# Two of eight heads' score rows brought by DMA instead of GpSimd, and the product with V regrouped into one block

### Which function is being tuned?

```python
def _layernorm(x, axis=-1, eps=1e-5):
    m = jnp.mean(x, axis=axis, keepdims=True)
    v = jnp.var(x, axis=axis, keepdims=True)
    return (x - m) / jnp.sqrt(v + eps)

# x: (16, 1024, 256) f32; adj: (16, 1024, 1024) f32, most entries 0
def _L0_gnn_ref(h, edge, adj_mask, W_q, W_k, W_v, W_e, W_o):   # H = 8 heads, HD = 32
    ...
    edge_bias = jnp.einsum('bij,h->bhij', edge, W_e[:, 0])
    scores = jnp.einsum('bhid,bhjd->bhij', q, k) / math.sqrt(HD) + edge_bias
    scores = jnp.where(adj_mask[:, None], scores, -jnp.inf)
    attn = jax.nn.softmax(scores, axis=-1)
    out = jnp.einsum('bhij,bhjd->bhid', attn, v)
    out = out.transpose(0, 2, 1, 3).reshape(b, n, D)
    return out @ W_o.T

def _L1_gnn_ref(x, adj, gamma, beta, W_self, W_neigh):
    ...
    d_out = jnp.sum(adj, axis=1)
    d_in = jnp.sum(adj, axis=2)
    ...
    neighbor = jnp.einsum('bij,bjf->bif', L, xn)    # L = I - scaled adj
    return jax.nn.softplus(xn @ W_self + neighbor @ W_neigh)

def _L2_gnn_ref(...):    # x + relu((adj @ h) @ W_rel + b_rel + h @ W_root), h = layer_norm(x)
def _L3_gnn_ref(...):    # relu(((1 + eps) * x + adj @ x) @ W1 + b1) @ W2 + b2

    x = _layernorm(x + _L0_gnn_ref(x, adj, adj, ...), axis=-1)
    x = _layernorm(x + _L1_gnn_ref(x, adj, ...), axis=-1)
    x = _layernorm(x + _L2_gnn_ref(x, adj, ...), axis=-1)
    x = _layernorm(x + _L3_gnn_ref(x, adj, ...), axis=-1)
```

### What does the change do?

GpSimd no longer copies the rows of heads 2 and 6. The sync engine issues one DMA of 512 KB (128 partitions of 4 KB) within SBUF for each of these rows, at an address that depends on the head's sign, so 256 such transfers in the whole program; it issues them in order with the stacking of q, whose second half is split into quarters around them, and with the stores and loads of the batch. `row` has seven slots in place of five, and one of the two `adj_sided` buffers has moved to memory of its own to make room. The product with V of four units is one block of 64 small products in one turn, placed between the scores and the transposes of that turn, one turn later than its first half stood; the turn in which its result is taken over (OUT_LAG) is the same as before. ScalarE's two row sums of adj for a tile, which followed each other in one turn of eight, are now in two turns, four apart. The arithmetic is the same.

```diff
--- before.py
+++ after.py
@@ -46,12 +46,15 @@
-    ROW_SLOTS = 5
+    ROW_SLOTS = 7
+    DMA_HEADS = (2, 6)
+    POOL_HEADS = H - len(DMA_HEADS)
     PT_SLOTS = 6
-    AV_STEPS = ((0, 4), (4, 8))
+    AV_STEPS = ((0, 8),)
     EARLY_ADJ = 3
     LAG = 2
-    OUT_LAG = LAG + G + len(AV_STEPS)
+    AV_LAG = LAG + G + 1
+    OUT_LAG = AV_LAG + len(AV_STEPS)
     TURNS = UNITS + LAG + EARLY_ADJ
     SCALE = float(HD) ** -0.5
     TERMS = 3
...
@@ -126,6 +129,9 @@
+        sided_at = place[0]
+        place[0] += 8 * KB
+
...
@@ -149,7 +155,7 @@
-        adj_sided = [at(f"adj_sided{i}", o, [P, 2 * N], F32) for i, o in enumerate((x0_at, m + 44 * KB))]
+        adj_sided = [at(f"adj_sided{i}", o, [P, 2 * N], F32) for i, o in enumerate((x0_at, sided_at))]
...
@@ -202,6 +208,10 @@
+        def pool_rows(n):
+
+            return n // H * POOL_HEADS + sum(h not in DMA_HEADS for h in range(n % H))
+
         def moves(who, k):
...
@@ -364,12 +376,26 @@
             def batch(b, v, has_next):
-                for pair in range(2, NP):
-
-                    sp.wait_ge(scores.sem, scores.at(b, 2 * H * (pair - 1)))
-                    stack_q(b, v, pair)
-
-                sp.wait_ge(bias_done.sem, bias_done.at(b, H * (NT - 1)))
+                for t in range(NT):
+                    sp.wait_ge(sided.sem, sided.at(b, 3 * t + 3))
+                    sp.sem_inc(sp_passed)
+                    for i, h in enumerate(DMA_HEADS):
+                        n = H * t + h
+                        if n >= ROW_SLOTS:
+                            sp.wait_ge(pT_ps.sem, pT_ps.at(b, 2 * (n - ROW_SLOTS) + 2))
+                        sp.sem_inc(sp_passed)
+                        sp.dma_start(row[:, n % ROW_SLOTS, :], adj_sided[t % 2][:, bass.ds(shift[i], N)])\
+                            .then_inc(row_in[i].sem, 16)
+                        if t in (2, 4):
+
+                            pair = t // 2 + 1
+                            sp.wait_ge(scores.sem, scores.at(b, 2 * H * (pair - 1)))
+                            stack_q(b, v, pair, (2 * i, 2 * i + 1))
+
+                sp.wait_ge(bias_done.sem, bias_done.at(b, POOL_HEADS * (NT - 1)))
+                sp.sem_inc(sp_passed)
+                sp.wait_ge(row_in[1].sem, row_in[1].at(b, 16 * (NT - 1)))
+                sp.sem_inc(sp_passed)
                 load_x(b)
...
@@ -408,6 +434,8 @@
             for pair in range(2):
                 stack_q(0, 0, pair)
+            sp.wait_ge(we_steps, 9)
+            shift = [nc.sync.value_load(side[0:1, h:h + 1], min_val=0, max_val=N) for h in DMA_HEADS]
...
@@ -470,7 +499,8 @@
-                    pool.wait_ge(bias_done.sem, bias_done.at(b, H * (t - 1)))
+                    pool.wait_ge(bias_done.sem, bias_done.at(b, POOL_HEADS * (t - 1)))
+                    pool.wait_ge(row_in[1].sem, row_in[1].at(b, 16 * (t - 1)))
                 pool.sem_inc(pool_passed)
                 nc.gpsimd.tensor_scalar(adj_sided[t % 2][:, N:2 * N], adj_n[v][:, t, :], 0.0, -MASKED, ALU.is_equal,
                                         ALU.mult).then_inc(sided.sem, 1)
...
@@ -490,12 +520,13 @@
-                    if n >= ROW_SLOTS:
-
-                        pool.wait_ge(pT_ps.sem, pT_ps.at(b, 2 * (n - ROW_SLOTS) + 2))
-                    pool.sem_inc(pool_passed)
-                    nc.gpsimd.tensor_copy(row[:, n % ROW_SLOTS, :], adj_sided[t % 2][:, bass.ds(shift[h], N)])\
-                        .then_inc(bias_done.sem, 1)
+                    if h not in DMA_HEADS:
+                        if n >= ROW_SLOTS:
+
+                            pool.wait_ge(pT_ps.sem, pT_ps.at(b, 2 * (n - ROW_SLOTS) + 2))
+                        pool.sem_inc(pool_passed)
+                        nc.gpsimd.tensor_copy(row[:, n % ROW_SLOTS, :], adj_sided[t % 2][:, bass.ds(shift[h], N)])\
+                            .then_inc(bias_done.sem, 1)
                     if h % 2 == 1 and h < H - 1 and t + 1 < NT:
...
@@ -609,16 +640,15 @@
                                 nc.scalar.activation(pT[:, u % PT_SLOTS, k % 2 * TPH:(k % 2 + 1) * TPH, :],
                                                      pT_bank(k).rearrange("p (j i) -> p j i", j=TPH), ACT.Copy)\
                                     .then_inc(pT_act.sem, 1)
-                    if n % H == H - 2 and n < UNITS:
-
-                        t = n // H
-                        if t % 2 == 0:
+                    if n % TPH == 2 and n < UNITS:
+
+                        t, half = n // H, n % H // TPH
+                        if t % 2 == 0 and half == 0:
                             act.wait_ge(adj_in[t // 2].sem, adj_in[t // 2].at(b, 16))
-                        for half in range(NH):
-                            if t >= 1 or half == 1:
-                                act.wait_ge(din_done.sem, din_done.at(b, NH * t + half))
-                            nc.scalar.activation(dropped, adj_n[v][:, t, half * HALF:(half + 1) * HALF], ACT.Copy,
-                                                 accum_out=d_part[:, 0, t, half:half + 1]).then_inc(din_done.sem, 1)
+                        if t >= 1 or half == 1:
+                            act.wait_ge(din_done.sem, din_done.at(b, NH * t + half))
+                        nc.scalar.activation(dropped, adj_n[v][:, t, half * HALF:(half + 1) * HALF], ACT.Copy,
+                                             accum_out=d_part[:, 0, t, half:half + 1]).then_inc(din_done.sem, 1)
                     if 0 <= n - UNITS - LAG < EARLY_ADJ:
                         adjT_high(n - UNITS - LAG)
                     if n >= OUT_LAG and (n - OUT_LAG) % G == 0 and (n - OUT_LAG) // G < GROUPS:
...
@@ -768,7 +798,11 @@
 
-                        dve.wait_ge(bias_done.sem, bias_done.at(b, n + 1))
+                        if n % H in DMA_HEADS:
+                            i = DMA_HEADS.index(n % H)
+                            dve.wait_ge(row_in[i].sem, row_in[i].at(b, 16 * (n // H + 1)))
+                        else:
+                            dve.wait_ge(bias_done.sem, bias_done.at(b, pool_rows(n + 1)))
...
@@ -1024,23 +1058,7 @@
-                    if LAG <= n < UNITS + LAG:
-                        u = n - LAG
-                        pe.wait_ge(probs.sem, probs.at(b, u + 1))
-                        for k in (2 * u, 2 * u + 1):
-
-                            if k >= 3 and moved_by("A", k - 3):
-                                pe.wait_ge(pT_act.sem, pT_act.at(b, moves("A", k - 2)))
-                            if k >= 3 and moved_by("D", k - 3):
-                                pe.wait_ge(pT_dve.sem, pT_dve.at(b, moves("D", k - 2)))
-                            for i in range(TPH):
-                                j = k % 2 * TPH + i
-                                last = nc.tensor.transpose(pT_bank(k)[:, i * P:(i + 1) * P],
-                                                           row[:, u % ROW_SLOTS, j * P:(j + 1) * P], ident)
-                            last.then_inc(pT_ps.sem, 1)
-                    if 0 <= n - UNITS - LAG < EARLY_ADJ:
-                        transpose_adj(n - UNITS - LAG)
-                    g, step = (n - LAG - G) // G, (n - LAG) % G
+                    g, step = (n - AV_LAG) // G, (n - AV_LAG) % G
                     if 0 <= g < GROUPS and step < len(AV_STEPS):
 
                         if step == 0:
@@ -1064,7 +1082,22 @@
                                                     row_inv[:, u:u + 1].to_broadcast([P, HD]), ident,
                                                     start=True, stop=True)
                         last.then_inc(av.sem, 1)
-
+                    if LAG <= n < UNITS + LAG:
+                        u = n - LAG
+                        pe.wait_ge(probs.sem, probs.at(b, u + 1))
+                        for k in (2 * u, 2 * u + 1):
+
+                            if k >= 3 and moved_by("A", k - 3):
+                                pe.wait_ge(pT_act.sem, pT_act.at(b, moves("A", k - 2)))
+                            if k >= 3 and moved_by("D", k - 3):
+                                pe.wait_ge(pT_dve.sem, pT_dve.at(b, moves("D", k - 2)))
+                            for i in range(TPH):
+                                j = k % 2 * TPH + i
+                                last = nc.tensor.transpose(pT_bank(k)[:, i * P:(i + 1) * P],
+                                                           row[:, u % ROW_SLOTS, j * P:(j + 1) * P], ident)
+                            last.then_inc(pT_ps.sem, 1)
...
```

More of the change, by code:

```diff
@@ L223, in gnn_stack_kernel @@
         dve_passed = sem("dve_passed")
+        sp_passed = sem("sp_passed")
         w1_hi_done = sem("w1_hi_done")
@@ L241, in gnn_stack_kernel @@
         v_dve = tally("v_dve", 2)
-        bias_done = tally("bias_done", UNITS)
+        bias_done = tally("bias_done", NT * POOL_HEADS)
+        row_in = [tally(f"row_in{i}", 16 * NT) for i in range(2)]
         sided = tally("sided", 3 * NT)
@@ L351, in stack_k, with stack_q @@
                             .then_inc(k_stacked.sem, 16)
-            def stack_q(b, v, pair):
```

(12 more changed lines are left out.)

### What did one profiled run look like?

How to read it: one execution, slowest core, us unless ns; L and a number is a source line. 1 busy time by engine, 2 the same in 40 slices (tenths; PEclk the granted TensorE clock), 3 DMA queues, 4 the chain that set the end, 5 groups by cost and what they waited for, 6 DMA issues and landing times.

```text
span 5175.5 us, 115859 instructions
## 1 busy us (share of the span) xinstructions
PE 4887.0 (94%) x43520; PEld 3969.6 (77%) x43520; DVE 3264.6 (63%) x6560; ACT 2766.9 (53%) x5634; POOL 2639.4 (51%) x2394
## 2 busy tenths in 40 slices
PE   7999999999999999999999999999999999999998
PEld 5777777877778777787777777777787777877777
DVE  5748467484764847658376583765838557385673
ACT  5728356283662826638265382753827547284471
POOL 6438174371843718447183471835618256292651
PEclk9999999999999999999999999999999999999999
DMA  4020030200302002021120201203011030110300
GB/s 115 20 78 22 9 91 18 78 22 15 85 18 78 22 22 78 18 78 30 30 62 18 82 27 39 54 18 84 24 43 50 18 84 24 51 48 10 84 16 9
DMA packets 165509, 229.47 MB, mean 44 GB/s; under 512 B 22576, under 2 KB 123696, under 8 KB 164912
## 3 DMA queue, kind: packets, MB, share of 16 engines
q1 hardware_dynamic: 164912, 221.61, 15.6%
HBM read 104.08 MB, written 16.78 MB: 23 GB/s over the span
## 4 chain that ended last, share of the span: by engine, by line
PE 75%; issue 11%; ACT 6%; DVE 4%; POOL 2%; DVEq 0%; ACTq 0%; POOLq 0%
PE psum L1038 12%; PE psum L1055 8%; PE psum L959 8%; PE psum L958 8%; PE psum L957 8%; PE psum L1019 6%; PE psum L1104 4%; PE psum L1193 4%; PE psum L977 4%; ACT row L599 2%; PE psum L985 2%; PE psum L965 2%; PE psum L1133 2%; PE psum L1119 2%; ACT xn L634 1%
## 5 line engine op out<-in xcount | busy, mean ns | idle before, releaser
L774 DVE CUSTOM_DVE_ANT_0 row<-psum,row,we_neg 128x1024 f32<-128x1024 f32 x1024 | 1303.4, 1275 | 275.1 <-issue 240.0
L599 ACT ACTIVATE row<-row,neg_max 128x1024 f32<-128x1024 f32 x1024 | 1175.3, 1148 | 263.6 <-DVE neg_max L774 245.3
L1038 PEld LDWEIGHTS psum<-ident,row 128*128 128x128 f32 x8192 | 955.3, 143 | 278.6 <-ACT row L599 144.5
L497 POOL COPY row<-adj_sided 128x1024 f32 x1024 | 1042.3, 1042 | 227.2 <-PE psum L1038 203.4
L1038 PE MATMUL psum<-ident,row 128*128 128x128 f32 x8192 | 1115.6, 280 | 39.9 <-ACT row L599 12.8
L441 POOL TENSOR_SCALAR var_e<-mv 128x4 f32<-128x4 f32 x128 | 24.9, 195 | 1653.9 <-DVE mv L812 1653.9
L1019 PE MATMUL psum<-ks,qs 96*128 96x512 f32 x2048 | 749.6, 449 | 60.6 <-DVE neg_max L774 38.6
L784 DVE COPY pT<-psum 128x512 f32<-128x512 f32 x1024 | 702.7, 686 | 36.7 <-PE psum L1038 36.2
L609 ACT ACTIVATE pT<-psum 128x512 f32<-128x512 f32 x1024 | 594.3, 580 | 74.7 <-PE psum L1038 72.3
L1055 PE MATMUL psum<-pT,v_sb 128*32 128x128 f32 x16384 | 553.4, 275 | 59.8 <-issue 58.6
L957 PE MATMUL psum<-z_lo,adjT_hi 128*128 128x256 f32 x2048 | 600.0, 293 | 0.0
(11 more groups left out here) (124 smaller groups left out, 7405.5 us busy)
## 6 DMA issues: line engine op xcount, KB each, us to landing
adj_n<-in_adj_dram SPq DMA_DIRECT2D x64, 1024.0 KB, 7.3
x<-in_x_dram SPq DMA_DIRECT2D x32, 1024.0 KB, 5.5
ks<-k_hi SPq DMA_DIRECT2D x256, 128.0 KB, 2.5
qs<-q_hi SPq DMA_DIRECT2D x512, 64.0 KB, 2.0
ks<-k_lo SPq DMA_DIRECT2D x128, 128.0 KB, 2.5
qs<-q_lo SPq DMA_DIRECT2D x256, 64.0 KB, 2.0
out_dram<-y_out SPq DMA_DIRECT2D x32, 512.0 KB, 3.7
w_raw<-in_L_gnn_W_dram SPq DMA_DIRECT2D x1, 512.0 KB, 9.4
```

What stands on the lines that cost most here:

```text
L497: nc.gpsimd.tensor_copy(row[:, n % ROW_SLOTS, :], adj_sided[t % 2][:, bass.ds(shift[h], N)])\
L599: nc.scalar.activation(row[:, u % ROW_SLOTS, :], row[:, u % ROW_SLOTS, :], ACT.Exp, scale=-1.0, bias=neg_max[:, u:u + 1], accum_out=row_su ...
L774: nc.vector.tensor_tensor_reduce(row[:, n % ROW_SLOTS, :], score_pair(n), row[:, n % ROW_SLOTS, :], we_neg[:, n % H:n % H + 1], 3e38, ALU. ...
L1038: last = nc.tensor.transpose(pT_bank(k)[:, i * P:(i + 1) * P], row[:, u % ROW_SLOTS, j * P:(j + 1) * P], ident)
```

### How long did it take before?

| what | value |
|---|---|
| time, median of 3 runs | 5165.23 us (5161.57 to 5166.37) |
| the profiled execution's own time | 5177.28 us |
| its span, mean granted clock | 5175.5 us, 0.974 |
| busy PE / PEld | 4887.0 us (94%) / 3969.6 us (77%) |
| busy DVE / ACT / POOL | 3264.6 (63%) / 2766.9 (53%) / 2639.4 us (51%) |
| PT moves from PSUM: L784 DVE, L609 ACT | x1024, mean 686 ns; x1024, mean 580 ns |
| exponential, L599 ACT | x1024, mean 1148 ns |
| `adj_sided` on POOL, once a tile: L475, L480, L485 | x128 each, mean 3646, 2379, 2381 ns |
| row sums of adj, L620 ACT (stretch 380 to 500 us) | x14, mean 625 ns |
| DMA of q into the stack, 64 KB | 2.0 us to landing |
| DMA of the output, 512 KB | 3.7 us to landing |
| DMA, all queues | 229.47 MB, 44 GB/s; q1 15.6% of 16 engines' span |

### Did it help?

| | before | after |
|---|---|---|
| time, median | 5165.8 us (5161.57 to 5173.74, 4 runs) | 5008.43 us (5003.02 to 5026.58, 4 runs) |
| ratio, 95% interval | 1 | 0.97 (0.9672 to 0.9727) |
| span of the profiled execution, mean granted clock | 5175.5 us, 0.974 | 5008.1 us, 0.98 |
| four turns of the attention, mean over the middle of batches 1 to 15 | 8.68 us | 8.02 us |
| attention, first to last score pass of VectorE, sum of 16 batches | 2161.3 us | 2015.0 us |

The last three lines are added up from the start times of VectorE's score instruction (L774 before, L808 after) in the timeline. The granted clock is the share of TensorE's full clock that it ran at. Of the 167.4 us by which the profiled spans differ, 146.2 us lie in the attention and 18.7 us between the attentions, at which the change does not aim.

A forecast was written before the change was run, and what follows sets the result against it. The prediction took GpSimd, in an attention stage with four nearly full engines, to set the pace before, and VectorE and TensorE together after. Sum: 5165 - 148 (attention) + 48 (batch starts) = 5065 us, range 5005 to 5130 us.

The forecast's parts named there:

- GpSimd's lateness set the pace before: Attention stage: GpSimd needs 16.7 us of the 17.4 us of eight turns; two copies fewer leave 14.6 us.
- the ring of slots: Attention stage: five row slots, round which GpSimd's lateness was said to pass; the change makes them seven.
- The new pace: Attention after the change: VectorE and TensorE together bound it, 8.1 us for four turns, 0.55 to 0.6 us less per group.
- VectorE's and TensorE's sums: Attention, work in four turns: VectorE 7.9 to 8.2 us, TensorE 7.8 us.
- the removal of TensorE's short waits: Attention: seven slots and one block of V remove TensorE's short waits; no separate size given.
- 3 us back at each batch start: Batch starts: first DMA row issued only behind the last output store, about 3 us lost in each of 16 batches, 48 us.
- The rival on the slower side: Attention: 2.2 us block starves VectorE and ScalarE, DMA rows late; four turns 8.8 us, about 5240 us; chance of slower 0.09.

### Why the prediction held in its number and failed in its reasons

**The main cause is the place of the product with V on TensorE, not the DMA rows.** Before, each half of it stood behind the transposes and so ahead of the next turn's scores, and VectorE, which needs the scores at once, sat idle for them: 13.8 us in the 125 us from 383 us on. The profile of the kernel before names nothing that ended these waits, but each long one ends 0.17 or 0.18 us after the scores do. With the block moved behind the transposes and all else of the change kept, the kernel took 5165.7 us, ratio 0.9995 to before. With the product in one block, a turn later and ahead of the transposes, and nothing else changed, it took 5054.47 us, 115.7 us less. Ahead of the transposes the block delays only work that ScalarE and VectorE need later, and while it runs VectorE does the score pass for which the scores were just made.

Waits of the kernel before (total, times, longest), from 383 to 508 us, and of the kernel with the block behind the transposes, in the same stretch:

```profile
DVE row L774 <- issue: 13.8, 24, 0.9
```

```profile
DVE row L808 <- PE psum L1053: 15.0, 13, 1.2
```

**Four turns are VectorE's own work plus its idle time.** VectorE is busy 110.26 us of 125 us before, which is 7.66 us in 8.68 us; in the changed kernel it is busy 94.28 us of 100 us, 7.56 us in 8.02 us. The idle time in four turns is 0.15 + 0.88 us before, 1.15 us with the block behind the transposes, 0.44 us in the changed kernel, and 0.3 us with V in two halves ahead of the transposes. The rest of about 7.6 us is the same in all of them. Such a sum holds for any engine; it is made for VectorE because its idle time ended on the instructions that were moved. Two stretches of the kernel before and one of the changed kernel, busy time of PE, PEld, DVE, ACT and POOL, then granted clock, DMA share and GB/s:

```profile
383.00:483.00 100.00, 96.34 (x1263) 77.09 (x1261) 88.32 (x161) 88.71 (x174) 95.46 (x65) 0.99 0.08 18
383.00:508.00 125.00, 120.36 (x1591) 96.22 (x1589) 110.26 (x201) 110.50 (x216) 110.94 (x78) 0.99 0.09 23
```

```profile
383.00:483.00 100.00, 98.31 (x1372) 81.65 (x1371) 94.28 (x174) 94.55 (x188) 87.41 (x57) 1.00 0.24 81
```

The Trainium skill (Perfetto Trace Analysis, Optimization Strategy) says to look for the gaps on the engine to be improved and to make what ends them start sooner; the 0.88 us gap and its end agree with that.

**Failed: that GpSimd's lateness set the pace before.** The prediction took 16.7 us of GpSimd's work in 17.4 us as a sign that GpSimd held up the ring of slots. With two heads' rows by DMA and seven slots, but V and the row sums where they were, the kernel took 5176.66 us, ratio 1.0016. The trace of the kernel before already said so: from 380 to 500 us GpSimd's copies had 8.7 us of idle time ahead of them, and 8.2 us of it ended on TensorE's transposes, so GpSimd waited for TensorE. In the same stretch VectorE had 13.9 us of idle time ahead of its score passes, and the prediction did not ask what ended it. The rows by DMA do bring something once the order is right: with them put back on GpSimd and the rest kept, the ratio is 0.9751 in place of 0.97, as GpSimd then becomes the limit late in each batch.

**The new pace: close in size, and partly by luck.** Forecast were 8.1 us for four turns, from VectorE's and TensorE's sums, and 148 us of gain in 256 groups. Measured were 8.02 us. But VectorE's own work was put at 7.9 to 8.2 us, with no wait, and was about 7.6 us with 0.44 us of waiting, two misses that cancel. The work is less than the sum of its parts because the copy starts before the score pass ahead of it has ended (in the kernel with the block behind the transposes at 454.40 us, against 453.20 + 1.27 us). It was luck too that the change held both moves: the one that the forecast leaned on, the DMA rows, brought nothing alone, and the block of V, to which it gave only the removal of TensorE's short waits, brought most of the gain.

**Failed in size: 3 us back at each batch start.** The sum took 48 us for it and let the row's transfer begin only after the store had landed. In batch 1 the sync engine issues the second store at 368.09 us and the first DMA row at 368.76 us, and VectorE starts on that row at 372.61 us, after 1.08 us of waiting. The store's 3.4 us to landing and the row's 3.0 us, one after the other, would have made it 374.5 us: the transfer waited for its issue, not for the landing of the one before. The Trainium skill (DMA: Bandwidth & Descriptors, Two DMAs through the same engine are not ordered) says that descriptors of one queue start in order but are pipelined, and the trace agrees. Over the whole program VectorE waited 17.5 us for DMA rows, in 10 places, 7.95 us of it in the first batch. There the row is issued behind all the stacking of q, at 62.48 us. With the DMA rows and slots alone, the attention of the first batch took 142.34 us in place of 134.80 us, and that of the other 15 took 135.22 us on the mean in place of 135.10 us, so all starts together cost about 9 us, most of it once. The forecast gained 148 - 48 = 100 us in the attention and measured were 146.2 us, its starts included; these 46 us are most of the 57 us by which the forecast of 5065 us was too high. The other 11 us lie outside the attention.

**Missing: the spread of ScalarE's row sums.** The prediction gave it no term. With both sums put back into one turn, and the rest of the change kept, the kernel took 5072.96 us in place of 5008.43 us, of which 38.7 us show in the attention of the profiled executions. The two sums hold ScalarE for 1.37 us ahead of an exponential, which is more than its slack once four turns take 8.0 us; every second group of four turns then takes 8.38 us. In the slower cycle of before the same burst had room: all groups take 8.68 us alike.

**The rival on the slower side** was that a block of 2.2 us ahead of the transposes leaves VectorE and ScalarE without blocks to move, giving 8.8 us. The wait is real, and it is 0.44 us in four turns, less than half of the 1.03 us that it replaces. With V in two halves, each ahead of its turn's transposes, it is 0.3 us, and that kernel took 4996.73 us; there TensorE is busy in all of 105 us and is the limit itself.

### What carries over to other kernels?

Where engines are pipelined over turns and all nearly full, the fullest is not the limit by that. From 383 to 483 us of the kernel before TensorE shows 96.34 us of busy time and GpSimd 95.46 us, yet taking a quarter of GpSimd's copies away brought nothing, and VectorE, whose idle time mattered, was busy 88.32 us, the least of the four. TensorE was not simply full either: its weight loads for the transposes waited 6.3 us for ScalarE's exponentials, these 7.1 us for VectorE's score pass, and VectorE for the scores.

```profile
PEld psum L1038 <- ACT row L599: 6.3, 12, 0.6
```

```profile
ACT row L599 <- DVE neg_max L774: 7.1, 27, 0.3
```

So follow the waits back, and look at what the engine that ends them did just before. If that was work with slack, put it behind the instruction that is waited for; here this turned 1.03 us of idle time in four turns into 0.44 us. After it, look again: a burst of 1.37 us on ScalarE and GpSimd's own work each cost about 0.4 us in eight turns then, which the old wait had hidden.

### What did the runs show of the hardware?

- A DMA of 512 KB within SBUF, 128 partitions of 4 KB, takes 3.0 us from issue to landing (median of 256; 2.9 to 5.9 us), and its issue takes the sync engine 0.52 us. The 134 MB more per launch that these move (363.70 against 229.47 MB) slowed neither VectorE's score pass (1272 ns against 1275 ns) nor ScalarE's exponential (1146 against 1148 ns).
- TensorE ran its products in the order of the program: in none of the timelines shown did scores overtake a product with V ahead of them, though VectorE sat idle for them, 0.88 us before and 1.15 us with the block behind the transposes. The Trainium skill (TensorE: Matmul & The Clock Gate, Step-by-step: what each phase is for) says the same: products keep the order of the program, and only weight loads are pulled ahead.
- The stages between the attentions differ from batch to batch by their granted clock. The same place of two batches, 60 us behind the start of the gap; busy time of the five engines, then granted clock, DMA share and GB/s, both of the changed kernel:

```profile
866.70:886.70 20.00, 16.90 (x101) 14.80 (x100) 11.22 (x29) 6.46 (x13) 8.19 (x19) 1.00 0.00 0
```

```profile
554.10:574.10 20.00, 16.89 (x89) 14.55 (x89) 10.78 (x28) 6.15 (x13) 8.22 (x20) 0.85 0.00 0
```

TensorE was idle about 3 us of these 20 us in both, at full clock in one and at 0.85 in the other, which then is partly on the 1.2 GHz level. The gaps that hold them last 180.5 us and 187.2 us. Over all eight profiled kernels the sum of the 15 gaps lies between 2758.1 and 2776.8 us, with the changed kernel lowest and the kernel before highest. The mean granted clock of these two executions was 0.98 and 0.974. So part of the 18.7 us that the profiled spans differ by between the attentions is put down to the clock; that the change had no share in it was not tested by a run.
